# Scatters and subtractions in another order on GpSimd, a shorter last normalization, and part of the low halves on VectorE, in the routed stage of a decoder layer

### Which function is being tuned?

```python
# x: (16, 100, 128), ctx: (16, 1444, 128), 16 heads, all float32
x = layernorm(x + attn(x))                      # linear attention, gated
x = layernorm(x + cross_attn(x, ctx))           # softmax over 1444 keys, gated
logits = x @ Wr                                 # 8 experts
top_vals, top_idx = top_k(logits, 2)
rw = softmax(top_vals)
eo = (silu(x @ Wg[e]) * (x @ Wu[e])) @ Wd[e] / sqrt(12)   # hidden 512
x = layernorm(x + sum(rw * eo over the two experts of each token))
```

### What does the change do?

1. In the last phase but one, GpSimd makes the low rows and splits the last expert's weights, and issues two scatters, before it places the queries of the last batch; ten more scatters follow there, and twelve are left for the last phase.
2. The eight scatters of the second group begin after tile 16 and go two to a tile. The low halves of those four tiles (16 to 19), and of tiles 29 to 38, are made by VectorE; GpSimd's 24 gathers of the first group then stand in one row, and the low half of tile 39 follows them.
3. The routing of the second group is cut into eight pieces that VectorE does beside different tiles; some fills of TensorE, ScalarE and GpSimd move with them by one to three tiles. The expert's weights are copied one tile ahead, before the tile's product, instead of two tiles ahead behind it. Six row buffers replace four.
4. The last mean and variance come from an aggregating instruction of VectorE; GpSimd is left with one power for the first 12 batches and one for the last 4. The adds of the last 4 batches go batch by batch, each with its own gather semaphore.

The diff, cut to its core (the functions that cut the routing into pieces hold the instructions of before, with a few drains added):

```diff
-    PE_AT = {0: "Y", 3: "G", 5: "O", 8: "X", 10: "L", 13: "P"}
-    ACT_AT = {3: "G", 8: "X", 9: "B", 11: "E"}
-    DVE_AT = {0: "Y", 5: "O", 7: "N", 10: "L", 12: "R", 13: "P"}
-    POOL_AT = {0: "Y", 6: "N", 9: "B"}
-    SCATTER_FROM = 14
+    PE_AT = {0: "Y", 2: "G", 3: "O", 7: "X", 9: "L", 13: "P"}
+    ACT_AT = {2: "G", 7: "X", 8: "B", 11: "E"}
+    DVE_AT = {0: "Y", 3: "O", 6: "N", 9: "L", 10: "R", 11: "S", 13: "P", 14: "Q", 15: "U", 21: "W", 22: "V"}
+    POOL_AT = {0: "Y", 4: "N", 9: "B"}
+    SCATTER_FROM = 16
+    SCATTER_TO = SCATTER_FROM + SIZES[1]
     GATHER_FROM = SLOTS[0] + LAG + 1
+
+    def low_by_vector(i):
+
+        return SCATTER_FROM <= i < SCATTER_TO or GATHER_FROM <= i < NT - 1
+
+    def low_count(by_vector, i):
+
+        return sum(low_by_vector(j) == by_vector for j in range(i + 1))
...
                 nc.gpsimd.indirect_dma_start(out=G[:, b, c, :], out_offset=None, in_=eo_dram[g][:, :],
                                              in_offset=bass.IndirectOffsetOnAxis(ap=slot[:, c, b:b + 1], axis=0))\
-                  .then_inc(gathered[b // BPB], 16)
+                  .then_inc(gathered[EARLY + b - SPLIT if g else b // BPB], 16)
 
...
@@ -804,23 +816,27 @@
                         low_keys(later(batch, 2))
                 if not isinstance(batch[0], int) or 3 <= num(batch) + 3 < B:
                     norm_context(later(batch, 3))
+                if here == B - 2:
+                    for k in range(EARLY):
+                        low_rows(k)
+                    split_weights(staged(batch))
+                    pool.wait_ge(rows_lo, EARLY)
+                    pool.wait_ge(rows_zeroed, 32)
+                    pool.wait_ge(placed, 1)
+                    scatter(0, 0, 0)
+                    scatter(0, 0, 1)
                 if "B" in has:
                     place_max(later(batch, 1))
-                if staged(batch) is not None:
+                if staged(batch) is not None and here != B - 2:
                     split_weights(staged(batch))
                 if here == B - 4:
                     routing_constants()
                 if here == B - 2:
-                    for k in range(EARLY):
-                        low_rows(k)
-                    pool.wait_ge(rows_lo, EARLY)
-                    pool.wait_ge(rows_zeroed, 32)
-                    pool.wait_ge(placed, 1)
-                    for b in range(SPLIT // 3):
+                    for b in range(1, SPLIT // 2):
                         for c in range(2):
                             scatter(0, b, c)
                 if here == B - 1:
-                    for b in range(SPLIT // 3, SPLIT):
+                    for b in range(SPLIT // 2, SPLIT):
                         for c in range(2):
                             scatter(0, b, c)
 
...
 
-            routed = [(b, c) for b in range(SPLIT, B) for c in range(2)]
-            back = [(b, c) for b in range(SPLIT) for c in range(2)]
-            for i in range(NT):
-                low_hidden(i)
+            def last_power(g):
+
+                pool.wait_ge(var_done, g + 1)
+                blk = BLOCKS[g]
+                nc.gpsimd.tensor_tensor(RSTD[:, blk], RSTD[:, blk], minushalf[0:N, blk], ALU.pow).then_inc(rstd_done, 1)
+
+            for i in range(SLOTS[0] + LAG + 1):
+                if not low_by_vector(i):
+                    low_hidden(i)
                 if POOL_AT.get(i) == "Y":
                     gate_values(last_batch)
                 if POOL_AT.get(i) == "N":
                     token_moments(2 + 2 * TB, BLOCKS[1])
                 if POOL_AT.get(i) == "B":
                     low_rows(EARLY)
-                k = i - SCATTER_FROM
-                if k == 0:
+                if i == SCATTER_FROM:
                     pool.wait_ge(rows_lo, TB)
                     pool.wait_ge(placed, 2)
-                if 0 <= k < len(routed):
-                    scatter(1, *routed[k])
-                k = i - GATHER_FROM
-                if k == 0:
-                    for j in range(HS):
-                        pool.wait_ge(eo_stored[j], 16 * len(range(j, SLOTS[0], HS)))
-                if 0 <= k:
-                    for b, c in back[2 * k:2 * k + 2]:
-                        gather(0, b, c)
-            for b, c in back[2 * (NT - GATHER_FROM):]:
-                gather(0, b, c)
+                if SCATTER_FROM <= i < SCATTER_TO:
+                    for c in range(2):
+                        scatter(1, SPLIT + i - SCATTER_FROM, c)
+            for j in range(HS):
+                pool.wait_ge(eo_stored[j], 16 * len(range(j, SLOTS[0], HS)))
+            for b in range(SPLIT):
+                for c in range(2):
+                    gather(0, b, c)
+            low_hidden(NT - 1)
             for j in range(HS):
                 pool.wait_ge(eo_stored[j], 16 * len(range(j, NT, HS)))
-            for b, c in routed:
-                gather(1, b, c)
-            for k in range(TB):
-                token_moments(3 + 2 * TB + k, block_at(k))
+            for b in range(SPLIT, B):
+                for c in range(2):
+                    gather(1, b, c)
+                if b == SPLIT + 1:
+                    last_power(0)
+            last_power(1)
 
 
         @block.scalar
...
                 dve.wait_ge(silu_done, i + 1)
                 dve.wait_ge(up_filled, i + 1)
                 if i >= HS:
-                    dve.wait_ge(hlo_done, i - HS + 1)
+                    dve.wait_ge(d_done, i - HS + 1)
                 nc.vector.tensor_tensor(hh[i % HS][:, :], sg[i % 2][:, :], PS[:, 2 * (i % 2) + 1, :], ALU.mult)\
                   .then_inc(h_done, 1)
 
-            def add_experts(k):
-
-                dve.wait_ge(gathered[k], 16 * 2 * BPB)
+            def low_hidden(i):
+
+                dve.wait_ge(hhi_done, i + 1)
+                nc.vector.tensor_tensor(hlo[i % HS][:, :], hh[i % HS][:, :], hhi[i % HS][:, :], ALU.subtract)\
+                  .then_inc(hlo_made, 1)
+
+            def add_experts(k, batches):
+
+                dve.wait_ge(gathered[k], 16 * 2 * len(batches))
                 for c in range(2):
-                    for b in range(BPB * k, BPB * k + BPB):
+                    for b in batches:
                         nc.vector.scalar_tensor_tensor(X2[:, b, :], G[:, b, c, :], WT[:, c, b:b + 1], X2[:, b, :],
                                                        ALU.mult, ALU.add)
                     dve.drain()
-                block_stats(X2, k)
-
-            def last_norm(k):
-                block_norm(X2, k, 3 + 2 * TB + k).then_inc(y_done, 1)
+                for b in batches:
+                    nc.vector.bn_stats(tstat[:, b, :], X2[:, b, :])
+                dve.drain()
+                for b in batches:
+                    nc.vector.bn_aggr(MV[:, b, :], tstat[:, b, :])
+                dve.drain()
+
+            def last_variance(g):
+
+                nc.vector.tensor_scalar(RSTD[:, BLOCKS[g]], MV[:, BLOCKS[g], 1], EPS, None, ALU.add).then_inc(var_done, 1)
+
+            def last_norm(g, batches):
+
+                dve.wait_ge(rstd_done, g + 1)
+                for b in batches:
+                    ins = nc.vector.tensor_scalar(X2[:, b, :], X2[:, b, :], MV[:, b, 0:1], RSTD[:, b:b + 1],
+                                                  ALU.subtract, ALU.mult)
+                ins.then_inc(y_done, 1)
 
             copy_weights(0)
-            copy_weights(1)
             copy_values(last_batch)
             for i in range(NT):
+                if i + 1 < NT:
+                    copy_weights(i + 1)
+                if i and low_by_vector(i - 1):
+                    low_hidden(i - 1)
                 hidden(i)
-                if i + 2 < NT:
-                    copy_weights(i + 2)
                 if DVE_AT.get(i) in ("Y", "O"):
                     read_work(DVE_AT[i] + "0", last_batch)
                 if DVE_AT.get(i) == "N":
                     block_norm(X2, EARLY, 2 + 2 * TB).then_inc(x2_done, 1)
                 if DVE_AT.get(i) == "L":
-                    rank_experts(1, final.filled(dve, "logits"), final.reader("logits"))
+                    copy_logits(1, final.filled(dve, "logits"), final.reader("logits"))
                 if DVE_AT.get(i) == "R":
+                    compare_experts(1)
+                if DVE_AT.get(i) == "S":
+                    count_experts(1)
+                if DVE_AT.get(i) == "P":
+                    count_tiles(1, final.filled(dve, "place"))
+                if DVE_AT.get(i) == "Q":
+                    place_rows(1, final.filled(dve, "place"), final.reader("place"))
+                if DVE_AT.get(i) == "U":
+                    list_rows(1)
+                if DVE_AT.get(i) == "W":
                     routing_weights(1)
-                if DVE_AT.get(i) == "P":
-                    place_rows(1, final.filled(dve, "place"), final.reader("place"))
-            for k in range(TB):
-                add_experts(k)
-                if k:
-                    last_norm(k - 1)
```

(67 more changed lines are left out.)

### What did one profiled run look like?

The page is one execution under the profiler, slowest core; times in us unless marked ns, Lnnn a source line. Parts: engine busy times, 40 slices in busy tenths (PEclk is TensorE's granted clock), DMA queues, the critical chain, the costliest instruction groups (busy, mean ns, idle before and its releaser), DMA issues.

```text
span 945.7 us, 22545 instructions
## 1 busy us (share of the span) xinstructions
PE 726.6 (77%) x8175; PEld 416.4 (44%) x8175; DVE 651.3 (69%) x1394; ACT 540.1 (57%) x904; POOL 577.5 (61%) x756
## 2 busy tenths in 40 slices
PE   6676477898889898888889889889878647778610
PEld 3564233444444444444444444434434247768510
DVE  5659867678778778778787787786863136787434
ACT  3230302678778778778778778778636635556300
POOL 5777812266576776776774574676305746386885
PEclk9756657799999999999999999999967979799955
DMA  5100055316416245355465236243220111112111
GB/s 143 32 0 2 35 94 109 70 40 106 88 25 127 93 71 121 93 76 117 88 162 111 59 54 105 61 59 80 82 33 4 36 47 41 35 51 72 43 41 39
DMA packets 48926, 64.92 MB, mean 69 GB/s; under 512 B 7266, under 2 KB 33218, under 8 KB 48834
## 3 DMA queue, kind: packets, MB, share of 16 engines
q1 hardware_dynamic: 45762, 60.33, 30.2%
q0 software_dynamic: 3072, 3.30, 1.4%
HBM read 43.24 MB, written 20.35 MB: 67 GB/s over the span
## 4 chain that ended last, share of the span: by engine, by line
PE 45%; DVE 19%; POOL 15%; issue 10%; POOLq 3%; DVEq 3%; ACT 2%; DMA 1%; SPq 1%; ACTq 0%
PE PS L1614 14%; PE PS L1581 11%; DVE mxs L1322 11%; PE PS L1406 4%; POOL G L779 4%; PE PS L1597 4%; POOL rows_dram L773 3%; POOL hlo L832 3%; PE PS L1407 2%; PE PS L1408 2%; PE PS L1444 2%; PE PS L1503 1%; DVE X L1124 1%; POOL tsm L595 1%; DVEq L1325 1%
## 5 line engine op out<-in xcount | busy, mean ns | idle before, releaser
L1322 DVE TENSOR_REDUCE mxs<-PS 128x1 f32<-128x481 f32 (+1 forms) x624 | 382.2, 651 | 127.7 <-PE PS L1581 118.3
L960 ACT ACTIVATE pr<-PS 128x800 f32<-128x800 f32 (+1 forms) x384 | 310.4, 837 | 114.2 <-PE PS L1597 112.1
L1581 PE MATMUL PS<-khi,qbd 64*128 64x481 f16 (+1 forms) x576 | 193.0, 387 | 69.8 <-DVE mxs L1322 65.9
L1614 PE MATMUL PS<-pr,vs 128*18 128x200 f32 x3072 | 172.4, 343 | 0.3 <-ACT pr L960 0.3
L1597 PE MATMUL PS<-qs,ks 57*128 57x200 f16 x1536 | 166.1, 254 | 2.3 <-ACT pr L960 2.2
L1581 PEld LDWEIGHTS PS<-khi,qbd 64*128 64x128 f16 x576 | 52.3, 94 | 171.9 <-DVE mxs L1322 131.8
L698 POOL TENSOR_TENSOR klo<-exact,khi 128x361 f16<-128x361 f32 x64 | 55.9, 875 | 91.4 <-ACT exact L889 91.4
L689 POOL TENSOR_TENSOR xlo<-exact,xhi 128x512 f16<-128x512 f32 (+1 forms) x48 | 52.7, 1100 | 91.7 <-ACT exact L881 91.7
L1614 PEld LDWEIGHTS PS<-pr,vs 128*18 128x18 f32 x3072 | 72.1, 98 | 58.7 <-issue 28.1
L1597 PEld LDWEIGHTS PS<-qs,ks 57*128 57x128 f16 x1536 | 68.9, 96 | 52.3 <-issue 31.5
L832 POOL TENSOR_TENSOR hlo<-hh,hhi 128x512 f16<-128x512 f32 x40 | 50.6, 1266 | 42.5 <-ACT hhi L1008 42.0
(11 more groups left out here) (232 smaller groups left out, 1492.7 us busy)
## 6 DMA issues: line engine op xcount, KB each, us to landing
ks<-k_dram SPq DMA_DIRECT2D x192, 90.2 KB
ct<-in_ctx SPq DMA_DIRECT2D x16, 704.0 KB
k_dram<-khi SPq DMA_DIRECT2D x16, 361.0 KB, 3.2
k_dram<-klo SPq DMA_DIRECT2D x16, 361.0 KB, 4.3
xt<-rows_dram SPq DMA_DIRECT2D x40, 64.0 KB, 1.9
eo_dram<-eo SPq DMA_DIRECT2D x40, 64.0 KB, 1.7
wst<-in_L_ffn_Wg SPq DMA_DIRECT2D x8, 256.0 KB, 2.7
wst<-in_L_ffn_Wu SPq DMA_DIRECT2D x8, 256.0 KB, 3.0
```

Source lines behind the costliest of these rows:

```text
L960: nc.scalar.activation(pr[u % 4][0:w, :, :, :].rearrange("p g h q -> p g (h q)"), score[h][0:w], ACT.Exp, scale=SCALE).then_inc(exp_done, 1)
L1322: nc.vector.reduce_max(mxs[s][:, tile, c:c + 1], mxp[unit_slot(s, unit)][:, 0:CHW[c]], AXL.X)\
L1581: nc.tensor.matmul(dst, rows, khi[s][half, keys], start=True, stop=True).then_inc(mx_filled, 1)
L1614: last = nc.tensor.matmul(pvp[32 * c:32 * c + 2 * VW, 2 * N * h:2 * N * (h + 1)], vs[s][:, place:place + 2, :].rearrange("p g i -> p (g i) ...
```

### How fast was the old version?

| | |
|---|---|
| time, median of three runs | 947.47 us (946.1 to 948.17) |
| profiled execution, its own time | 947.47 us |
| its span | 945.7 us |
| PE busy | 726.6 us (77%) |
| DVE busy | 651.3 us (69%) |
| ACT busy | 540.1 us (57%) |
| POOL busy | 577.5 us (61%) |
| chain that ended last, by engine | PE 45%, DVE 19%, POOL 15%, issue 10% |

### What happened to the run time?

The kernel now needs 2.8% less time.

The changed kernel takes 920.91 us (median of 4 runs, 918.23 to 923.65) against 947.61 us for the kernel before on the same chip: 26.7 us less, a ratio of 0.9721 with a 95% interval of 0.9688 to 0.9754. The span of the profiled execution went from 945.7 to 920.3 us.

A forecast was written before the change was run, and what follows sets the result against it. GpSimd was taken to set the pace at both ends of the routed stage. Savings of 10 (start), 2.5 (middle), 9 (gathers) and 11.5 us (tail) summed to 33 us, so about 915 us, range 906 to 930 us.

The forecast's parts named there:

- The tail: From the last gather's end to the span's end, 23 us, mostly four moments chains on GpSimd: about 11.5 us, so 11.5 saved.
- The start: Start of the routed stage: some 11 us of GpSimd work moves into its 705 to 718 us gap; tiles begin about 10 us sooner.
- the silent one: Start, first comparison of the ranking to the last batch's maximum: work in GpSimd's gap was given a change of 0 us there.
- The middle: First tile to first gather: earlier routing and two scatters to a tile spare a wait for second-group rows, about 2.5 us.
- The gathers: First gather to last, 56 us on GpSimd: eleven low halves of 1.266 us take 14 us, of which 9 are saved.
- The other side: Tile loop: weights copied one tile ahead put 1.39 us in series in 40 tiles, costing 55 us, 970 us; slower 0.04.

### Why was the prediction right in direction and 6 us too low?

Forecast were 915 us, within 906 to 930; measured were 920.9 us, 26.7 less than before where 33 were expected. The main cause of the gain is the end of the kernel, as forecast: from the end of the last gather to the end of the span the time fell from 23.0 to 10.1 us, and with the last normalization of before put back alone the kernel took 931.95 us, 11.0 more.

- **The tail**, from the end of the last gather to the end of the span, was forecast to lose 11.5 us and lost 12.9; the 11.5 us that the forecast left there, an estimate without a measured row behind it, came out at 10.1. Before, GpSimd worked out the moments of four blocks one after another behind all gathers, and VectorE normalized a block before it added the next but one. The order is what shortens the tail: with the new order and the moments still on GpSimd it was 11.4 us. The aggregate on VectorE matters for another reason: moments for twelve batches on GpSimd took 7.6 us among the gathers, 3.1 of them a pause, where the power alone takes 2.3, and that kernel took 927.62 us.

- **The start** was forecast to gain 10 us by moving low rows, weight split and two scatters into GpSimd's gap. The move is right in size: from the last batch's maximum to the first tile the time fell by 9.9 us, from 49.7 to 39.8. Counted from the first comparison of the ranking of experts, the tiles began only 6.8 us sooner. The step that failed is the silent one, that work in a gap of GpSimd is free. VectorE was ranking experts in that very gap. Two of its comparisons went from 0.95 us to 1.91 and 1.75, and the maximum, behind them on VectorE, came 3.1 us later, counted from the first comparison. With only GpSimd's old order at the start put back, comparisons took 0.95 us again, ranking to maximum fell by 2.5 us, and the kernel took 928.82 us. The net gain of the start is about 7 us. The Trainium skill ("SBUF — State Buffer", section "Who interferes with whom") says that a VectorE instruction with two inputs in SBUF contends with a GpSimd instruction that reads SBUF, while one with at most one SBUF input, outside the two-port performance modes, does not. The trace agrees for the ranking: two comparisons of two operands stretched, and the reduction at 705.67 us, with one operand, kept its 0.95 us beside a running split. One operand is no safeguard by itself: a copy of weights, which has one too, took 2.04 us instead of 0.96 at 832.18 us in the kernel before, beside a low half on GpSimd that began at 832.24.

- **The middle**, from the first tile to the first gather, was forecast to gain 2.5 us for a shorter wait for the second group's rows, and gained 4.4. That wait was 2.54 us in the kernel before and is gone, so this term was right. The rest, about 2 us, fits something that the forecast did not place here: the first gather used to stand right behind the low half of tile 29, made by GpSimd, and tiles came 2.1 us apart there; now it stands behind that of tile 28. With tile 29's low half back in that place, among ten put back on GpSimd, the stretch was 1.8 us longer, but other kernels with the same middle differ by as much. With the scatters one to a tile from tile 16 on and these low halves back on GpSimd, the rows came later even than before the change, TensorE waited 5.19 us for them, the stretch was 8.2 us longer and the kernel took 926.31 us.

- **The gathers** were forecast to end 9 us sooner relative to their start, and it was 2.9. The forecast read eleven low halves of 1.27 us between the first gather and the last; the trace of the kernel before has ten of about 1.17 us there, and nine of these went to VectorE, so some 10.5 us could go. That VectorE takes low halves from a busy GpSimd held: with ten of them back, and the gathers again two behind each, the stretch was 58.3 us instead of 53.1 and the time 925.62 us. Two things gave most of the 10.5 us back, and both were in the diff. The low half of the last tile is left to GpSimd behind the 24 gathers. It starts at 892.2 us although its high half had begun at 880.8; TensorE, the copy and the store follow, and GpSimd idles 4.2 us for them. With that low half on VectorE the eight last gathers followed at once, the stretch was 48.5 us, 4.6 less, and the kernel took 913.84 us, 7.1 less than the changed one; the trace shows no cause for the other 2.5. And the power for the first twelve batches, counted in the forecast as part of the tail, stands in the gathers' row: with the last normalization of before put back, and so no power there, the stretch was 50.6 us. The forecast did say that the last gathers wait for the last tile, but it put a number only on VectorE's pace, 3.1 us a tile, where the last copies came 2.4 us apart, and none on that low half's place in GpSimd's queue.

- **The other side**, that copying weights one tile ahead puts the copy in series with each tile and ends at 970 us, did not come. The high halves, in the view of their tile (shortest, median and longest in ns, first and last start), before and after:

```profile
L1008 ACT ACTIVATE hhi<-hh x40: 621/630/634, 772.0 to 898.9; 128x512 f16<-128x512 f32 x40
```

```profile
L1028 ACT ACTIVATE hhi<-hh x40: 622/630/632, 766.7 to 880.8; 128x512 f16<-128x512 f32 x40
```

From the first tile's high half to the last's it is 114.1 us instead of 126.9. The copies even became shorter, 1.10 us on average against 1.39. What the new place of the copies did by itself is not known, as no run put it back alone; nor is what the six row buffers did.

The last high half thus began 18.1 us sooner, but the last gather ended only 12.5 us sooner. Most of the 5.6 us between them is the wait described above: from the last high half's start to the last gather's end it was 23.8 us before and 29.4 after, and 24.8 with the last low half on VectorE.

### What carries over to other kernels?

Before work goes into an idle engine's gap, look at what the other engines do in that gap; here some 11 us moved into it cost 2.5 us on VectorE, ahead of everything else. When one engine issues all transfers, ask of each small instruction left in its stream what stands in front of it and who waits for it: one subtraction of 1.2 us behind 24 gathers cost 4.6 us by the trace. Moments of many blocks behind a bottleneck are best done once for the blocks that are late, and off that engine for those that are early.

### What did the runs show of the hardware that was not expected?

GpSimd's moments chain pauses at its first drain when gathers stand right in front of it: the pause between the chain's first three operations and the next was 3.44 us in the kernel before and with its last normalization put back, and 3.11 us with the chain among the gathers, but 0.50 us in the same chain after GpSimd had idled 3.47 us, and 0.16 us in the three chains that follow the first in the kernel before. In the changed kernel no moments chain stands behind these gathers. What the drain waits for is not shown.

A power on GpSimd grows with the columns: 1.04 us for 100x4 elements and 2.32 us for 100x12.

GpSimd and VectorE slow each other, and not only one: beside the ranking, GpSimd's cast took 1.33 us, where it takes 0.61 in the kernel before with no ranking beside it, and its subtraction 1.78 to 1.85 us instead of 1.16.
